# Where the column sums of the degree step are added: between the degree chains or behind each block's scaled features

## The chip, the cores and the metric

One core of one Trainium2 chip runs the whole program. The time is the device time of one execution in microseconds (us); the kernel before took 1014.25 us (median of 3 runs, 1013.65 to 1015.14). Besides these there is one execution taken by the hardware profiler, from which all durations below come.

## The reference, cut to what matters

```python
def _gcn_norm_dense(adj):                 # adj is 4096 x 4096, f32
    A = adj + jnp.eye(n)
    deg = A.sum(axis=1)
    d = jnp.where(deg > 0, rsqrt(deg), 0.0)
    return d[:, None] * A * d[None, :]
An = _gcn_norm_dense(adj)
h = relu(An @ (x @ W1) + b1)              # first aggregation
out = An @ (h @ W2) + b2                  # second aggregation
x = layernorm(x + out)
# then a two-head graph attention under the mask (adj > 0) | eye, ELUs, layernorms
```

`deg` of a row of `adj` is needed before that row's features can be scaled, and the scaled features are what the first aggregation multiplies. The change touches nothing but how `deg` is summed.

## The kernel before, in words

The 4096 rows are 32 blocks of 128 (`B = 32`). In the first aggregation, block b of the transposed matrix (128 x 4096, `adjT`) is loaded into one of four buffers (`colbuf`, `RING = 4`), and TensorE multiplies it by the block's scaled features `stat` into all eight PSUM banks: 16 matmul records to a block. A corner (blocks 0 to 15, columns 0 to 511; `corner`) is loaded once at the start and held, so that these blocks load 3584 columns and the first four blocks' degrees are known early.

The degree of block b has two parts. What lies in columns of blocks not yet loaded is loaded as rows of `adj` (`rowbuf`, two buffers) and summed by ScalarE (L597, one or two pieces, the sum is read out by a second record of L597). What lies in blocks already loaded comes out of `colacc`, a running sum over the loaded blocks: VectorE adds each loaded block onto it, GpSimd sums it over the partitions (L485), and VectorE picks this block's column out of it.

VectorE's program runs per block b (L879 to L939), strictly in this order:

- **own(b)**, L888: adds the 128 columns of block b in buffer b-1 onto `colacc` (blocks 4 and up). GpSimd's L485 waits for it.
- L892 to L896: waits for L485, picks the diagonal, sums it, adds 1.
- **add(b)**, L860 to L862 (`add_rest`): adds the columns behind block b of buffer b-1 onto `colacc`; 3584 columns for blocks 2 and 3, 3456 for block 4, 128 fewer for each later one. Block 1's is a copy.
- **deg(b)**, L903 or L906: adds ScalarE's row sum to the column part; L909; ScalarE's square root (L600); five small instructions to `d`.
- **stat(b)**, L931 and L932: adds the identity into the loaded block, scales the features. TensorE's block b waits for L932.
- L933, L937: the reciprocal and a diagonal for GpSimd's second sum (L478).

add(b) stands in front of deg(b) in blocks 1 to 16 (`HB2 = 16`) and behind L937 in blocks 17 to 30. For blocks 0 to 3 there is no own(b): L865 sums the second half of the corner for one block (128 columns x 8 held rows) and L872 adds the first half's sum, which one large L865 made ahead of all blocks.

The queues around it: SP issues the row load of block b once the row sum of b-2 is there (L372 to L374), and the load of `colbuf` b once TensorE is done with block b-4 (L376) and add(b-3) has read that buffer (L378). ScalarE's row sums and square roots stand in one order: the row sum of b+1 comes behind the square root of b.

Of the kernel before, what the change touches and what calls it, by code (L numbers as in the profile page):

```python
# [21 lines left out]
ALU = mybir.AluOpType  # L22
ACT = mybir.ActivationFunctionType
AX_X = mybir.AxisListType.X

P = 128
# [39 lines left out]
def build(nc, t, out):  # L66
    N, C = t["adj"].shape[0], t["W1"].shape[0]
    K = (t["weights"].shape[1] - C - 6) // (3 * C + 2)
    B = N // P
# [9 lines left out]
    CB, CR = BPG, B // 2  # L79
    CP = 2  # L80
# [6 lines left out]
    with ctx:  # L87
        block_scope = ctx

        def sb(name, shape, dtype, scope=None):  # L90
            return (scope or block_scope).enter_context(nc.sbuf_tensor(name, shape, dtype))

        def sem(name):
            return block_scope.enter_context(nc.semaphore(name))
# [43 lines left out]
        Rrow = sb("Rrow", [P, 2, WIDE], F32)  # L138
# [33 lines left out]
        colacc = xT0  # L172
# [12 lines left out]
        corner_part = Rrow[:, 0, 0:CB * P]  # L185
# [6 lines left out]
        corner = sb("corner", [P, CR, CB * P], F32, held)  # L192
# [17 lines left out]
        def sems(names):  # L210
            return [sem(name) for name in names.split()]
# [5 lines left out]
        corner_summed = sem("corner_summed")  # L217
# [10 lines left out]
        own_ready, colown_done, colacc_done, colrow_ready, colpart_step = sems(  # L228
            "own_ready colown_done colacc_done colrow_ready colpart_step")
# [49 lines left out]
        def cols(k, n=P):  # L279
            return slice(k * n, (k + 1) * n)  # L280
# [16 lines left out]
        def row_parts(b):  # L297

            from_block = CR if b < CB else b
            lo, mid = from_block * P, (from_block + (B - from_block) // 2) * P  # L300
            return [(lo, mid), (mid, N)] if N - lo >= N // 4 else [(lo, N)]

        HB2 = B // 2
# [26 lines left out]
        def late(n):  # L330

            if n < AHEAD:
                return rowbuf[:, n, :], ROUNDS * RING + AHEAD + RING + n
            return colbuf[:, n - AHEAD, :], ROUNDS * RING + AHEAD + n - AHEAD
# [506 lines left out]
        def _(v):  # L841
# [10 lines left out]
            def add_rest(b):  # L852

                before, rest = (b - 1) % RING, slice(max(b + 1, CB) * P, N)
                if b < CB:
                    v.wait_ge(near_loaded[before], 16 * ((b - 1) // RING + 1))
                if b <= HB2:
                    v.wait_ge(col_loaded[before], 16 * ((b - 1) // RING + 1))
                if b == 1:
                    v.tensor_copy(colacc[:, rest], colbuf[:, before, rest]).then_inc(colacc_done, 1)  # L860
                else:
                    v.tensor_tensor(colacc[:, rest], colacc[:, rest], colbuf[:, before, rest], ALU.add).then_inc(colacc_done, 1)  # L862

            def over_corner(out, rows, columns, done):
                v.tensor_reduce(out, corner[:, rows, columns].rearrange("p j n -> p n j"), AX_X, ALU.add).then_inc(done, 1)  # L865

            def corner_sums(b):

                own = cols(b)
                over_corner(colacc[:, own], slice(CR // CP, CR), own, corner_summed)  # L870
                v.wait_ge(corner_summed, b + 2)
                v.tensor_tensor(colacc[:, own], colacc[:, own], corner_part[:, own], ALU.add).then_inc(colown_done, 1)  # L872

            v.wait_ge(corner_loaded[0], 16)
            over_corner(corner_part[:, :], slice(0, CR // CP), slice(0, CB * P), corner_summed)
            v.wait_ge(xw_done, NG)
            v.wait_ge(corner_loaded[1], 16)
            corner_sums(0)
            for b in range(B):  # L879
                u = b % RING  # L880
                before, own = (b - 1) % RING, cols(b)
                if b >= CB:
                    if b == CB:
                        v.wait_ge(near_loaded[before], 16 * ((b - 1) // RING + 1))
                    if b == HB2:
                        v.wait_ge(col_loaded[before], 16 * ((b - 1) // RING + 1))
                    v.wait_ge(colacc_done, b - 1)
                    v.tensor_tensor(colacc[:, own], colacc[:, own], colbuf[:, before, own], ALU.add).then_inc(colown_done, 1)  # L888
                elif b + 1 < CB:
                    corner_sums(b + 1)  # L890
                v.wait_ge(colrow_ready, b + 1)
                v.tensor_tensor(colown[:, :], colrow[:, b % 2, :], ident[:, :], ALU.mult).then_inc(colpart_step, 1)  # L892
                v.wait_ge(colpart_step, 3 * b + 1)
                v.tensor_reduce(colpart[:, :], colown[:, :], AX_X, ALU.add).then_inc(colpart_step, 1)
                v.wait_ge(colpart_step, 3 * b + 2)
                v.tensor_scalar(colpart[:, :], colpart[:, :], 1.0, None, ALU.add).then_inc(colpart_step, 1)  # L896
                if 1 <= b <= HB2:
                    add_rest(b)
                v.wait_ge(colpart_step, 3 * b + 3)
                parts = row_parts(b)  # L900
                v.wait_ge(rowsum_done, b + (1 + ROW_CREDIT))
                if len(parts) == 2:
                    v.scalar_tensor_tensor(out=small[:, 0:1], in0=rowpart[:, b % 2, 0:1], scalar=colpart[:, :],  # L903
                                           in1=rowpart[:, b % 2, 1:2], op0=ALU.add, op1=ALU.add).then_inc(deg_step, 1)
                else:
                    v.tensor_scalar(small[:, 0:1], rowpart[:, b % 2, 0:1], colpart[:, :], None, ALU.add).then_inc(deg_step, 1)  # L906
                v.wait_ge(deg_step, b * DS + 1)

                v.tensor_scalar(small[:, 1:2], small[:, 0:1], TINY, None, ALU.max).then_inc(deg_ready, 1)  # L909
                v.tensor_scalar(small[:, 2:3], small[:, 0:1], 0.0, TINY, ALU.is_gt, ALU.add).then_inc(deg_step, 1)  # L910
                v.wait_ge(deg_step, b * DS + 2)
                v.wait_ge(root_ready, b + 1)
                d = d_all[:, b:b + 1]
                v.reciprocal(small[:, 4:5], small[:, 3:4]).then_inc(deg_step, 1)
                v.wait_ge(deg_step, b * DS + 3)
                v.scalar_tensor_tensor(out=small[:, 6:7], in0=small[:, 4:5], scalar=small[:, 1:2], in1=small[:, 4:5],
                                       op0=ALU.mult, op1=ALU.mult).then_inc(deg_step, 1)
                v.wait_ge(deg_step, b * DS + 4)
                v.tensor_scalar(small[:, 7:8], small[:, 6:7], -0.5, 1.5, ALU.mult, ALU.add).then_inc(deg_step, 1)
                v.wait_ge(deg_step, b * DS + 5)  # L920
                v.scalar_tensor_tensor(out=d, in0=small[:, 4:5], scalar=small[:, 7:8], in1=small[:, 2:3],
                                       op0=ALU.mult, op1=ALU.mult).then_inc(deg_step, 1)
                v.wait_ge(deg_step, b * DS + 6)
                v.wait_ge(pe_block, b + 1)
                v.wait_ge(xw_ready, b // RING + 1)
                if b < CB:
                    own = corner[:, b, cols(b)]
                else:
                    v.wait_ge(near_loaded[u], 16 * (b // RING + 1))
                    own = colbuf[:, u, cols(b)]  # L930
                v.tensor_tensor(own, own, ident[:, :], ALU.add)  # L931
                v.tensor_scalar(stat[:, u, :], xw_g[:, b, :], d, None, ALU.mult).then_inc(stat_ready, 1)  # L932
                v.reciprocal(dinv_all[:, b:b + 1], d).then_inc(deg_step, 1)  # L933
                v.wait_ge(deg_step, b * DS + 7)
                if b >= RING:
                    v.wait_ge(dinv_ready, b - RING + 1)
                v.tensor_scalar(diag[:, u, :], ident[:, :], dinv_all[:, b:b + 1], None, ALU.mult).then_inc(diag_ready, 1)  # L937
                if HB2 < b < B - 1:
                    add_rest(b)  # L939
            v.tensor_tensor(d2_all[:, :], d_all[:, :], d_all[:, :], ALU.mult).then_inc(mix_step, 1)  # L940
            v.wait_ge(consts, 16)
# [75 lines left out]
            for n in range(LATE):  # L1017
                block, b = late(n)
# [772 lines left out]
```

## Time and profile before

| what | value |
|---|---|
| median of 3 runs | 1014.25 us |
| the profiled execution | 1012.49 us, of which 1010.7 us are its span |
| first aggregation (first to last block on TensorE) | 28.78 to about 268 us of the span |
| TensorE busy over the span | 962.5 us (95%) |
| VectorE busy over the span | 742.2 us (73%) |
| granted TensorE clock, mean | 0.985 |
| loads of `colbuf` (1024 KB), median from issue to landing | 15.7 us |

The page says that TensorE is busy nearly all the time. A view of windows gives the same by stage, with the share of the DMA engines; the view of waits says who was waited for; a timeline gives single instructions with start, duration and, in brackets, idle time of the engine before it and who ended it.

### The profile page before, as it was taken

Reading aid. Unit: us, or ns where it says so; the run is one execution under the profiler, and the core shown is the slowest. Engines: PE = TensorE matmul, PEld = TensorE weight load, DVE = VectorE, ACT = ScalarE, POOL = GpSimd, SP = SyncE. Lnnn points to the kernel's source line nnn. Section 1 sums busy time; section 2 is a strip of 40 time slices with the busy share of each in tenths; the row PEclk is TensorE's granted clock in tenths of the full one; section 3 lists DMA queues with packets and bytes.
Section 4 is the critical chain, followed back from the end, with each engine's and each line's share of the span. In section 5 each row is a group of like instructions: output and inputs, shape, how many; then the busy total and the mean of one; then the engine's idle time right before and its main releaser. Section 6 shows DMA issues by size and latency. Waiting matters only on the chain. (4 is left out here: it accounts for less than half of the span.)

```text
span 1010.7 us, 9258 instructions
## 1 busy us (share of the span) xinstructions
PE 962.5 (95%) x2491; PEld 455.4 (45%) x2492; DVE 742.2 (73%) x1321; ACT 485.5 (48%) x756; POOL 193.0 (19%) x194
## 2 busy tenths in 40 slices
PE   4888999999999999999999999999999999999993
PEld 3333344444644444444655454444444444444541
DVE  4977777765657434428788677888779998988977
ACT  3244433221200000000098769777776888978774
POOL 0322233233159000005600001000000101010013
PEclk9899999999999999999999999999999999999997
DMA  9999999999399999992322222323223232323211
GB/s 363 415 418 418 418 416 417 415 416 392 146 359 395 381 379 381 378 379 123 112 74 74 93 73 72 95 62 105 62 63 92 85 105 85 103 68 100 84 52 42
DMA packets 71377, 220.08 MB, mean 218 GB/s; under 512 B 5350, under 2 KB 44838, under 8 KB 61222
## 3 DMA queue, kind: packets, MB, share of 16 engines
q1 hardware_dynamic: 67360, 205.87, 53.9%
q10 hardware_dynamic: 3974, 13.73, 3.4%
q8 instruction: 15, 0.25, 0.1%
q14 instruction: 28, 0.23, 0.1%
HBM read 199.63 MB, written 19.96 MB: 217 GB/s over the span
## 5 line engine op out<-in xcount | busy, mean ns | idle before, releaser
L1493 PE MATMUL ps<-T,Yw 128*128 128x512 f32 x1024 | 444.3, 593 | 0.7 <-DVE T L1140 0.6
L1493 PE MATMUL ps<-colbuf,stat 128*128 128x512 f32 x800 | 349.2, 595 | 0.0
L1166 DVE SCALAR_TENSOR_TENSOR T<-T,mring 128x2048 f32<-128x2048 f32 x125 | 286.0, 2288 | 63.3 <-ACT T L678 62.4
L678 ACT ACTIVATE T<-Rrow,small,ratio 128x1024 f32<-128x1024 f32 x250 | 294.8, 1232 | 62.7 <-PE ps L1493 62.4
L1493 PEld LDWEIGHTS ps<-T,Yw 128*128 128x128 f32 x1024 | 194.2, 190 | 237.1 <-issue 229.6
L1493 PEld LDWEIGHTS ps<-colbuf,stat 128*128 128x128 f32 x800 | 152.5, 191 | 191.1 <-issue 191.1
L597 ACT ACTIVATE W<-W 128x1024 f32<-128x1024 f32 (+13 forms) x57 | 61.6, 1081 | 63.4 <-DMA W<-in_adj 62.6
L615 ACT ACTIVATE stat<-xw_g 128x128 f32 x20 | 6.2, 309 | 158.8 <-PE ps L1493 152.2
L539 POOL TENSOR_SCALAR rs<-sumsq 128x4 f32<-128x4 f32 x14 | 14.8, 1056 | 323.2 <-ACT squares L725 323.2
L994 DVE TENSOR_SCALAR mtile<-colbuf 128x4096 uint8<-128x4096 f32 x28 | 66.7, 2384 | 13.0 <-DMA mask<-mtile 11.7
L485 POOL PARTITION_ALL_REDUCE Rrow<-W x32 | 36.1, 1128 | 163.9 <-DVE W L888 139.3
L990 DVE TENSOR_TENSOR colbuf<-colbuf,ident 128x128 f32 (+1 forms) x24 | 7.0, 290 | 79.5 <-DMA colbuf<-in_adjT 79.5
L862 DVE TENSOR_TENSOR W<-W,colbuf 128x3584 f32<-128x3584 f32 (+27 forms) x29 | 62.2, 2146 | 0.0
L1493 PE MATMUL ps<-colbuf,xw_g 128*128 128x512 f32 x128 | 57.5, 593 | 0.0
L600 ACT ACTIVATE small<-small 128x1 f32<-128x1 f32 x32 | 6.5, 203 | 93.6 <-DVE small L909 93.6
L892 DVE TENSOR_TENSOR Rrow<-Rrow,ident 128x128 f32<-128x128 f32 x32 | 18.4, 576 | 33.6 <-POOL Rrow L485 33.6
L478 POOL PARTITION_ALL_REDUCE W<-diag x32 | 36.6, 1143 | 13.1 <-DVE diag L937 13.1
L1493 PE MATMUL ps<-corner,stat 128*128 x32 | 18.6, 664 | 19.9 <-DVE stat L932 19.8
L1493 PEld LDWEIGHTS ps<-colbuf,xw_g 128*128 128x128 f32 x128 | 23.8, 190 | 27.3 <-issue 26.8
L1493 PE MATMUL ps<-mixed,numS 128*128 128x257 f32 (+1 forms) x128 | 32.2, 397 | 3.1 <-DVE A L1229 2.4
L1493 PEld LDWEIGHTS ps<-mixed,numS 128*128 128x128 f32 x128 | 25.2, 199 | 14.4 <-issue 9.9
L1493 PE MATMUL ps<-W,xw_g 128*128 128x512 f32 x64 | 29.2, 596 | 0.0
(202 smaller groups left out, 705.4 us busy)
## 6 DMA issues: line engine op xcount, KB each, us to landing
colbuf<-in_adjT SPq DMA_DIRECT2D x48, 1024.0 KB, 15.7
colbuf<-in_adjT SPq DMA_DIRECT2D x24, 2048.0 KB, 10.3
mring<-mask SPq DMA_DIRECT2D x128, 256.0 KB, 2.7
mask<-mtile ACTq DMA_DIRECT2D x26, 512.0 KB, 10.1
colbuf<-in_adjT SPq DMA_DIRECT2D x16, 768.0 KB, 15.2
W<-in_adjT SPq DMA_DIRECT2D x4, 2048.0 KB, 10.5
W<-in_adj SPq DMA_DIRECT2D x12, 512.0 KB, 12.3
Rrow<-s_src SPq DMA_DIRECT2D x9, 512.0 KB, 4.1
```

Of the source, the lines that this page charges most:

```text
L478: pool.partition_all_reduce(dinv_row[:, cols(b)], diag[:, b % RING, :], P, bass.bass_isa.ReduceOp.add)\
L485: pool.partition_all_reduce(colrow[:, b % 2, :], colacc[:, cols(b)], P, bass.bass_isa.ReduceOp.add)\
L539: pool.tensor_scalar(rs[:, half_of(part)], sumsq[:, half_of(part)], 1.0 / C, LN_EPS, ALU.mult, ALU.add)\
L597: last = act.activation(row, row, ACT.Copy, accum_out=rowpart[:, b % 2, part:part + 1])
L600: act.activation(small[:, 3:4], small[:, 1:2], ACT.Sqrt).then_inc(root_ready, 1)
L678: last = act.activation(T[:, c % TS, j, :], Rrow[:, g % 2, :], ACT.Relu, scale=ratio[:, c * JB + j:c * JB + j + 1], bias=small[:, 8:9])
L862: v.tensor_tensor(colacc[:, rest], colacc[:, rest], colbuf[:, before, rest], ALU.add).then_inc(colacc_done, 1)
L892: v.tensor_tensor(colown[:, :], colrow[:, b % 2, :], ident[:, :], ALU.mult).then_inc(colpart_step, 1)
L990: v.tensor_tensor(own, own, ident[:, :], ALU.add).then_inc(own_ready, 1)
L994: v.tensor_scalar(mtile[:, tile, :], block, 0.0, None, ALU.is_gt).then_inc(tile_step, 1)
L1166: v.scalar_tensor_tensor(out=tile, in0=tile, scalar=1.0, in1=mring[:, c % TS, :, :].rearrange("p b n -> p (b n)"), op0=ALU.add, op1=ALU.mu ...
L1493: return pe.matmul(*args, skip_group_check=True, **kw)
```

## The change

For blocks 1 to 16, add(b) moves from its place between L896 and deg(b) to the end of the block, behind L937, as blocks 17 to 30 have it. The held corner is summed ahead of all blocks by halving: 8 held rows x 512 columns become 4, 2 and 1 by three additions of 2048, 1024 and 512 columns, once for each half of the corner, and four additions of 128 columns put the halves together. The strided sums of L865 and the L872 inside blocks 0 to 2 go.

```diff
-            v.wait_ge(corner_loaded[0], 16)
-            over_corner(corner_part[:, :], slice(0, CR // CP), slice(0, CB * P), corner_summed)
+            halve(Rrow[:, :, :].rearrange("p s n -> p (s n)"), 0, corner_part)
             v.wait_ge(xw_done, NG)
             v.wait_ge(corner_loaded[1], 16)
-            corner_sums(0)
+            halve(colacc[:, N // 2:N], 1, colacc[:, 0:CW])
+            for b in range(CB):
+                v.tensor_tensor(colacc[:, cols(b)], colacc[:, cols(b)], corner_part[:, cols(b)], ALU.add).then_inc(colown_done, 1)
             for b in range(B):
...
-                elif b + 1 < CB:
-                    corner_sums(b + 1)
                 v.wait_ge(colrow_ready, b + 1)
...
-                if 1 <= b <= HB2:
-                    add_rest(b)
                 v.wait_ge(colpart_step, 3 * b + 3)
...
-                if HB2 < b < B - 1:
+                if 1 <= b < B - 1:
                     add_rest(b)
```

```diff
+            def halve(scratch, k, out):
+                row0, wide = k * (CR // CP), CR // CP // 2
+                a = corner[:, row0:row0 + wide, :].rearrange("p j n -> p (j n)")
+                b = corner[:, row0 + wide:row0 + 2 * wide, :].rearrange("p j n -> p (j n)")
+                v.tensor_tensor(scratch[:, 0:4 * CW], a, b, ALU.add).then_inc(corner_summed, 1)
+                v.wait_ge(corner_summed, 3 * k + 1)
+                v.tensor_tensor(scratch[:, 0:2 * CW], scratch[:, 0:2 * CW], scratch[:, 2 * CW:4 * CW], ALU.add)\
+                    .then_inc(corner_summed, 1)
+                v.wait_ge(corner_summed, 3 * k + 2)
+                v.tensor_tensor(out, scratch[:, 0:CW], scratch[:, CW:2 * CW], ALU.add).then_inc(corner_summed, 1)
+                v.wait_ge(corner_summed, 3 * k + 3)
```

## Rows read from the trace of the kernel before

**Rows 1.** The page: busy time, share of the span, instructions of each engine
```profile
PE 962.5 (95%) x2491; PEld 455.4 (45%) x2492; DVE 742.2 (73%) x1321; ACT 485.5 (48%) x756; POOL 193.0 (19%) x194
```
**Rows 2.** Two windows: length, busy time of each engine, granted clock, DMA share, GB/s
```profile
60.00:70.00 10.00, 7.82 (x18) 3.42 (x19) 7.93 (x22) 4.74 (x8) 2.28 (x3) 1.00 1.02 422
210.00:220.00 10.00, 10.00 (x24) 4.37 (x23) 7.59 (x31) 1.34 (x4) 2.41 (x3) 1.00 1.02 421
```
**Rows 3.** Waits from 0 to 260 us: us in total, times, longest
```profile
DVE Rrow L892 <- POOL Rrow L485: 33.6, 28, 1.2
...
PE ps L1493 <- DVE stat L932: 19.8, 12, 11.0
...
DVE small L906 <- ACT W L597: 0.6, 1, 0.6
```
**Rows 4.** Timeline of PE, first matmuls of blocks 4, 16 and 20: start, duration
```profile
60.82 1.12 PE L1493 MATMUL ps<-corner,stat 128*128 x2 [1.25 <-DVE stat L932]
...
153.91 1.12 PE L1493 MATMUL ps<-colbuf,stat 128*128 128x512 f32 x2
...
181.47 1.02 PE L1493 MATMUL ps<-colbuf,stat 128*128 128x512 f32 x2
```
**Rows 5.** Timeline of DVE, block 5: own(5), add(5), deg(5), own(6)
```profile
60.98 0.28 DVE L888 TENSOR_TENSOR W<-W,colbuf 128x128 f32<-128x128 f32 x1
...
63.51 3.62 DVE L862 TENSOR_TENSOR W<-W,colbuf 128x3328 f32<-128x3328 f32 x1
67.05 0.21 DVE L903 SCALAR_TENSOR_TENSOR small<-rowpart,colpart 128x1 f32<-128x1 f32 x1
...
69.47 0.28 DVE L888 TENSOR_TENSOR W<-W,colbuf 128x128 f32<-128x128 f32 x1
```
**Rows 6.** Timeline of DVE, block 24: own(24), add(24) at the end, own(25)
```profile
201.56 0.29 DVE L888 TENSOR_TENSOR W<-W,colbuf 128x128 f32<-128x128 f32 x1
...
206.65 1.08 DVE L862 TENSOR_TENSOR W<-W,colbuf 128x896 f32<-128x896 f32 x1
207.76 0.29 DVE L888 TENSOR_TENSOR W<-W,colbuf 128x128 f32<-128x128 f32 x1
```
**Rows 7.** Groups of L862 by form: add(4) and add(16), mean ns after the comma
```profile
L862 DVE TENSOR_TENSOR W<-W,colbuf 128x3456 f32<-128x3456 f32 x1 | 3.7, 3748 | 0.0
...
L862 DVE TENSOR_TENSOR W<-W,colbuf 128x1920 f32<-128x1920 f32 x1 | 2.1, 2148 | 0.0
```
**Rows 8.** Timeline of DVE: the corner's sums ahead of block 0
```profile
14.29 7.16 DVE L865 TENSOR_REDUCE Rrow<-corner 128x512 f32<-128x4096 f32 x1 [12.86 <-DMA corner<-in_adjT]
21.38 1.92 DVE L865 TENSOR_REDUCE W<-corner 128x128 f32<-128x1024 f32 x1
```
**Rows 9.** Timeline of DVE: deg(4), deg(17), stat(20) with the instruction ahead of it
```profile
58.55 0.21 DVE L903 SCALAR_TENSOR_TENSOR small<-rowpart,colpart 128x1 f32<-128x1 f32 x1
...
156.73 0.22 DVE L903 SCALAR_TENSOR_TENSOR small<-rowpart,colpart 128x1 f32<-128x1 f32 x1
...
179.68 0.29 DVE L931 TENSOR_TENSOR colbuf<-colbuf,ident 128x128 f32<-128x128 f32 x1 [0.31 <-DVE d_all L921]
179.89 0.28 DVE L932 TENSOR_SCALAR stat<-xw_g,d_all 128x128 f32<-128x128 f32 x1
```
**Rows 10.** Timeline of ACT: end of the row sums of blocks 1, 2 and 4
```profile
30.09 0.19 ACT L597 ACTIVATION_READ_ACCUMULATOR W<-W 128x1 f32 x1
...
37.03 0.19 ACT L597 ACTIVATION_READ_ACCUMULATOR W<-W 128x1 f32 x1
...
52.65 1.70 ACT L597 ACTIVATE W<-W 128x1792 f32<-128x1792 f32 x1 [0.41 <-DMA W<-in_adj]
54.25 0.19 ACT L597 ACTIVATION_READ_ACCUMULATOR W<-W 128x1 f32 x1
```
**Rows 11.** Waits of the SP queue from 0 to 260 us: us in total, times, longest
```profile
SPq L374 <- ACT W L597: 166.2, 30, 7.5
...
SPq L380 <- PE ps L1493: 5.1, 4, 1.8
```

More of the change, by code:

```diff
@@ L862, in add_rest @@
                     v.tensor_tensor(colacc[:, rest], colacc[:, rest], colbuf[:, before, rest], ALU.add).then_inc(colacc_done, 1)
[L864 to L872, printed above, removed]
+            CW = CB * P
+            def halve(scratch, k, out):
[9 more added lines that the diff above has]
+                v.wait_ge(corner_summed, 3 * k + 3)
             v.wait_ge(corner_loaded[0], 16)
-            over_corner(corner_part[:, :], slice(0, CR // CP), slice(0, CB * P), corner_summed)
+            halve(Rrow[:, :, :].rearrange("p s n -> p (s n)"), 0, corner_part)
             v.wait_ge(xw_done, NG)
             v.wait_ge(corner_loaded[1], 16)
-            corner_sums(0)
+            halve(colacc[:, N // 2:N], 1, colacc[:, 0:CW])
+            for b in range(CB):
+                v.tensor_tensor(colacc[:, cols(b)], colacc[:, cols(b)], corner_part[:, cols(b)], ALU.add).then_inc(colown_done, 1)
             for b in range(B):
```

## The prediction

> **What bounds the kernel now.** I read the page first, then the windows of the first 260 us, then the waits, then timelines of single engines. The page puts TensorE at 95% of the span [rows 1]; whatever moves TensorE's end of the first aggregation moves all that follows, since TensorE hardly waits behind it. So the question is only when TensorE leaves the first aggregation.
>
> Inside it three things run at nearly one pace. The DMA engines are full in the windows at 60 and at 210 us (share 1.02 in both) [rows 2], and they take requests in the order of issue; so a row or a block lands when all bytes ahead of it have landed, and no earlier release of a buffer brings it forward. TensorE is busy 7.82 of 10 us at 60 us and 10.00 of 10 at 210 us [rows 2]: early on it waits for stat(b), 12 times and 19.8 us in all, of which 11.0 is the start [rows 3]; later it is behind its own work. From 153.91 (block 16) on it doesn't stop; from there to 181.47 (block 20) are four blocks, 6.89 us each [rows 4]. VectorE between the two never waits for data but once (0.6 us); its only steady wait is GpSimd's sum, 1.2 us a block [rows 3], which is part of its own chain. So VectorE's program is a serial chain, and blocks 4 to 16 come out at its pace.
>
> How far may VectorE be late before TensorE feels it? stat(20) ends at 179.89 + 0.28 = 180.17, TensorE starts block 20 at 181.47 [rows 4, 9]: 1.30 us later. Where TensorE waits for VectorE it starts about 0.14 us behind stat, so the free lag is 1.16 us. Block 20 is the tightest of those behind block 16.
>
> **The change part by part: the corner.** It removes 7.16 us ahead of all blocks and a sum of 1.92 us for each of four blocks [rows 8], with a small addition behind each. It adds two rounds of halving. L862 is the same kind of addition: between 3456 and 1920 columns it goes from 3.748 to 2.148 us [rows 7], 1.04 us per 1000 columns and 0.15 fixed. So 2048, 1024 and 512 columns cost 2.28 + 1.22 + 0.68 = 4.2 us a round, an estimate from that slope. The first round then ends at 14.29 + 4.3 = 18.6; the second half of the corner lands by 21.38 at the latest, as L865 did not wait there [rows 8]. My value is 19.6 (VectorE would then be idle about 1 us). The second round ends at 23.9, and block 0 comes out where it did. What is gained is the 2 us for each of blocks 1 to 3.
>
> But these blocks then run into the landings. The row sum of block 1 ends at 30.09 + 0.19 = 30.28 and that of block 2 at 37.22 [rows 10], so deg(1) is at 30.4 and deg(2) at 37.3. Behind deg(2) come 2.4 us to the end of the block, add(2) with 3.9, 0.8 to deg(3) at about 44.5; then 2.4, add(3) with 3.9, own(4), GpSimd and the column part (2.65): VectorE is ready for deg(4) at 53.5. ScalarE's second piece for block 4 starts at 52.65 when its row lands, and ends at 54.25 + 0.19 = 54.44 [rows 10]. So **deg(4) is at 54.54** instead of 58.55 [rows 9], set by the DMA queue, with 1 us of slack for all that I have estimated so far: halving at twice my price would change nothing.
>
> **The change part by part: add(b) behind the block.** 4.01 us of lead at block 4 look like a gain, but 3.75 of them are add(4), which now stands behind deg(4) and ahead of deg(5). What remains is 0.26 us. From there on a block's length is read from two rows. With the addition in the middle, own(5) to own(6) take 69.47 - 60.98 = 8.49 us with an add of 3.62 [rows 5]: 4.87 us and the add. With the addition at the end, own(24) to own(25) take 207.76 - 201.56 = 6.20 with an add of 1.08 [rows 6]: 5.12 us and the add. So the new order costs **0.25 us a block**. Where it comes from is in the same rows: deg(5) at 67.05 starts 0.08 us before the add recorded at 63.51 + 3.62 = 67.13 has ended, as it needs nothing of it [rows 5], whereas own(25) needs the add's result and starts 0.03 us behind its end at 207.73 [rows 6]; 0.11 there, as much again because the wait for L896 no longer lies under the add, and the rest in the change of place.
>
> The sum to deg(17): 54.54, thirteen blocks (4 to 16) at 5.12 = 66.56, and thirteen adds from 3.748 to 2.148 in equal steps, mean 2.948 [rows 7] = 38.33. That is **159.43, against 156.73** before [rows 9]: VectorE is 2.70 us later. (Before, the same stretch had twelve cycles at 4.87, the adds 5 to 16 and a block without an add.) Row sums don't limit this: in blocks 5 to 16 VectorE comes after ScalarE, as it does now.
>
> Blocks 17 to 31 are unchanged, so stat stays 2.70 us late there, at stat(20) too. TensorE's free lag takes 1.16 of it: 2.70 - 1.16 = **1.54 us later on TensorE**, and from block 20 on to the end nothing gives it back, since TensorE runs through. The 0.31 us in front of stat(20) [rows 9] has no cause that I can see; if it doesn't come back, the lag there is 0.27 more and the sum 1.3. The earlier stat of blocks 4 to 12 (up to 4 us) lets TensorE start these earlier, but it then waits in later ones: by block 16 it waits for stat again, and the lead is gone.
>
> **Queues.** No transfer is added or moved. SP's load of block b into `colbuf` now waits for an add(b-3) that comes at the end of its block. SP's waits are nearly all on row sums (166.2 us in 30) and 5.1 us on TensorE, none on VectorE [rows 11]. The add ends 2.65 us before the next deg, and the row sum at most about 4 us before it; with 0.9 us for issuing the row ahead, the new wait is up to 0.4 us per block. Behind it stand only SP's next loads, and a load lands some 15 us after its issue while the DMA engines stay at a share of 1.02 [rows 2], so there is always work in hand. I cost it at nothing; without that cover it would be 0.4 us per late block. GpSimd and ScalarE get the same work at the same places of the cycle.
>
> **Rivals.** (a) *The wait behind the add costs more than in blocks 17 and up*, where adds are shorter and the program around them is the same only in the source. Each 0.1 us per block is 1.3 us by block 17. It decides from 0.04 us on: 2.0 us in the end. The lower end is my 0.25; the upper is an idle of 0.31 us as the one in front of L931 [rows 9] in each block in place of 0.03, which is 13 x 0.28 = 3.6 more, 5.1 us in all. At 0.1 us it gives 1.54 + 1.3 = 2.8 us: 1017.1. For it: thirteen blocks multiply any small error. Against it: rows 6 is no single case; the timeline repeats that cycle from block 17 to block 26, with the one idle.
>
> (b) *No bubble*: the moved add costs what it did, 4.87 a block. Then deg(17) is at 159.43 - 13 x 0.25 = 156.18, 0.55 us earlier than now. TensorE at block 20 would be bound by stat(20) 0.55 us earlier, and gain 1.16 + 0.55 = 1.7 us: 1012.5. More isn't to be had, as the landings come next. What speaks against it is rows 5 beside rows 6. The Trainium skill has a rule for this case (VectorE: DVE Perf Modes, "The DRAIN you can't avoid"): behind every VectorE operation the pipe is flushed before the next starts, and eight copies took the same time with a semaphore after each as with one after the last. By that rule the wait behind the add costs nothing, which is this rival, 1012.5. The trace doesn't agree: an independent instruction starts 0.08 us before the add's recorded end, a dependent one 0.03 us behind it [rows 5, 6].
>
> (c) *Nothing is seen*: the delay stays within TensorE's lag, because the idle at block 20 is gone and the bubble is half as large (0.12 a block): 2.70 - 1.6 = 1.1 late against 1.43, so 0 us, 1014.2.
>
> **How the numbers follow.** The profiled execution took 1012.49 us, 1.8 less than the median of 1014.25; its span is 1010.7. By the sum it would be 1014.0. On the scale of the medians the forecast is 1014.25 + 1.54 = **1015.8 us**. 0.2% of this time is 2.0 us, about what a measurement of this kernel can tell from no change; so the forecast, though slower, counts as within. Chances: forecast 0.52 (own range 1014.6 to 1016.2), all within 0.2%; (a) 0.30, slower; (b) 0.10, of which 0.04 beyond 0.2%, as 1.7 us is near it; (c) 0.08, of which 0.02 on the fast side. So faster 0.06, within 0.2% 0.64, slower 0.30. The range goes from 1013.0, which leaves out most of (b), to 1018.4, which leaves out the upper third of (a).
>
> **What would show it.** deg(4) at 54.5; own-to-own cycles of 5.12 us and the add in blocks 4 to 16; deg(17) near 159.4; TensorE without an idle wait before blocks 1 to 5, then waiting for stat in blocks 6 to 20 instead of up to 14; block 20 starting near 183.0. A cycle of 4.9 and the add would show (b), 5.2 or more (a). I am wrong if row 4 lands earlier than 52.6 (then the DMA queue was not full), if TensorE's waits end at block 14, or if something behind the first aggregation takes up 1.5 us.

## The result

The changed kernel takes 1017.24 us (median of 20 runs, 1014.75 to 1021.56) against 1015.26 us for the kernel before, run anew beside it (median of 20, 1012.49 to 1017.38). The ratio is **1.0023, 95% interval 1.0014 to 1.0032**: 2.3 us slower, 1.4 to 3.3. (The ratio is not the quotient of the two medians, which differ by 1.98 us.) Forecast were 1015.8 us, 1.54 us over a median of 1014.25 from 3 runs.

The stretch that the change touches came out nearly as worked out. DVE of the changed kernel, timeline: deg(4), own(5), add(5), own(6), then deg(17) and stat(20) (L906 is now deg, L895 own, L935 stat):

```profile
54.57 0.22 DVE L906 SCALAR_TENSOR_TENSOR small<-rowpart,colpart 128x1 f32<-128x1 f32 x1 [0.33 <-ACT W L597]
...
60.79 0.29 DVE L895 TENSOR_TENSOR W<-W,colbuf 128x128 f32<-128x128 f32 x1
...
65.88 3.62 DVE L862 TENSOR_TENSOR W<-W,colbuf 128x3328 f32<-128x3328 f32 x1
69.53 0.29 DVE L895 TENSOR_TENSOR W<-W,colbuf 128x128 f32<-128x128 f32 x1
...
159.65 0.22 DVE L906 SCALAR_TENSOR_TENSOR small<-rowpart,colpart 128x1 f32<-128x1 f32 x1
...
182.60 0.29 DVE L934 TENSOR_TENSOR colbuf<-colbuf,ident 128x128 f32<-128x128 f32 x1 [0.31 <-DVE d_all L924]
182.81 0.28 DVE L935 TENSOR_SCALAR stat<-xw_g,d_all 128x128 f32<-128x128 f32 x1
```

deg(4) waits 0.33 us for the row sum: it is set by the landing, at 54.57. own(5) to own(6) take 69.53 - 60.79 = 8.74 us with an add of 3.62: 5.12 us and the add, where rows 5 have 4.87 for the same block. deg(17) is at 159.65, 2.92 us behind rows 9. The idle of 0.31 us in front of stat(20) has come again at the same block.

PE of the changed kernel, timeline: the first matmuls of blocks 6, 15, 16 and 20, and the first product of the next step (`weights,hT`, from `times_w2`). I take it as the mark for the end of the aggregation, though a few matmuls of the last block still stand between these products:

```profile
74.46 1.12 PE L1496 MATMUL ps<-corner,stat 128*128 x2 [1.21 <-DVE stat L935]
...
147.16 1.12 PE L1496 MATMUL ps<-corner,stat 128*128 x2 [0.41 <-DVE stat L935]
...
154.63 5.84 PE L1496 MATMUL ps<-colbuf,stat 128*128 128x512 f32 x13 [0.35 <-DVE stat L935]
...
183.23 0.69 PE L1496 MATMUL ps<-colbuf,stat 128*128 128x512 f32 x1
...
261.44 1.10 PE L1496 MATMUL ps<-weights,hT 128*128 128x128 f32 x8
```

and the same mark in the kernel before:

```profile
259.58 1.11 PE L1493 MATMUL ps<-weights,hT 128*128 128x128 f32 x8
```

Behind its start TensorE runs without an idle wait through block 5, then waits for stat from block 6 to 20 (from block 17 on for less than 0.3 us), where it did so from block 4 to 14 before. Block 20 starts at 183.23 instead of 181.47 [rows 4], 0.14 us behind its stat, and the aggregation ends **1.86 us later**. The DMA engines are as full as before, in the windows of rows 2:

```profile
60.00:70.00 10.00, 10.00 (x24) 4.37 (x23) 7.97 (x18) 4.73 (x8) 2.21 (x3) 1.00 1.01 418
210.00:220.00 10.00, 10.00 (x25) 4.50 (x24) 6.70 (x24) 1.36 (x5) 4.26 (x4) 1.00 1.02 420
```

The two profiled spans, 1010.7 and 1016.1 us, differ by 5.4 us, far more. 1.9 of it is the aggregation; the rest lies behind it, and further profiles below show as much without the change.

### The profile page after: what moved, and what is told of

Read it like the earlier page. It is cut to its first block and busy times, and to the rows that moved or that the text cites. A ratio compares the mean times of both kernels' runs of the same rounds, so it can differ in the third digit from the quotient of the medians.

```text
span 1016.1 us, 9259 instructions
## 1 busy us (share of the span) xinstructions
PE 965.9 (95%) x2491; PEld 457.4 (45%) x2492; DVE 736.2 (72%) x1322; ACT 486.6 (48%) x756; POOL 191.4 (19%) x194
## 5 line engine op out<-in xcount | busy, mean ns | idle before, releaser
L862 DVE TENSOR_TENSOR W<-W,colbuf 128x3584 f32<-128x3584 f32 (+27 forms) x29 | 62.3, 2147 | 0.0
L478 POOL PARTITION_ALL_REDUCE W<-diag x32 | 41.9, 1308 | 9.9 <-DVE diag L940 9.9
```

The source lines that it names most:

```text
L478: pool.partition_all_reduce(dinv_row[:, cols(b)], diag[:, b % RING, :], P, bass.bass_isa.ReduceOp.add)\
```

## The experiments

Six other kernels ran, one of them twice, and the kernel before and the changed one were profiled a second time. In the table, deg and the end of the aggregation are read from the timelines, the cycle is own to own less the add, in a block between 5 and 16 without an idle; the end is against 259.58. e5, e6 and e7 ran once each (1019.57, 1018.96 and 1015.21 us, beside one run of the kernel before at 1014.81), which is too little for a ratio.

| kernel | deg(4) | cycle | deg(17) | end of aggregation | ratio to before (95%) |
|---|---|---|---|---|---|
| before | 58.55 | 4.88 | 156.73 | 259.58 | |
| before, second profile | 58.42 | 4.88 | 156.62 | -0.10 | |
| changed | 54.57 | 5.13 | 159.65 | +1.86 | 1.0023 (1.0014 to 1.0032) |
| e4 changed, again | 54.66 | 5.12 | 159.74 | +1.95 | 1.0041 (1.0025 to 1.0057) |
| e1 corner alone | 54.96 | 4.88 | 155.85 | -1.52 | 0.9986 (0.9972 to 1.0000) |
| e9 corner alone, again | 54.71 | 4.87 | 155.76 | -1.54 | 0.9991 (0.9975 to 1.0007) |
| e8 corner, late adds moved | 54.60 | 4.87 | 155.68 | -1.74 | 0.9987 (0.9972 to 1.0002) |
| e2 move alone | 55.56 | 5.13 | 160.94 | +3.15 | 1.0046 (1.0030 to 1.0062) |
| e3 add directly behind stat | 54.45 | 5.00 | 157.82 | -0.35 | 1.0007 (0.9992 to 1.0021) |
| e5 before, one wait more | 58.95 | 5.00 | 158.66 | +1.93 | |
| e6 changed, first half twice | 55.27 | 5.13 | 160.57 | +2.50 | |

**The two parts of the change, each alone.** e1 keeps the halving and puts the adds back; e2 keeps the adds at the end and puts the strided sums back.

```diff
 e1, against the changed kernel
+                if 1 <= b <= HB2:
+                    add_rest(b)
                 v.wait_ge(colpart_step, 3 * b + 3)
...
-                if 1 <= b < B - 1:
+                if HB2 < b < B - 1:
                     add_rest(b)
```

```diff
 e2, against the kernel before
-                if 1 <= b <= HB2:
-                    add_rest(b)
                 v.wait_ge(colpart_step, 3 * b + 3)
...
-                if HB2 < b < B - 1:
+                if 1 <= b < B - 1:
                     add_rest(b)
```

> The corner is summed by halving as in the changed kernel, but add(b) of blocks 1 to 16 stays between the column part and deg(b). Theory (the move costs 0.25 us a block of VectorE's chain, the corner gives back about 3.5 us by block 4): deg(4) near 55.0 us, cycles of 4.87 us and the add, so VectorE meets the landing of the rows from about block 10 on; deg(17) near 155.8 us against 156.73 before; TensorE's block 20 about 2 us earlier than before, and the whole about 1.8 to 2.1 us faster than before (ratio 0.998). Rival (the halving is what makes the changed kernel slower, by late starts of the first blocks): as slow as the changed kernel, 1.9 us slower than before.

> The corner is summed as before by the strided sums, but add(b) of blocks 1 to 16 stands behind the block. Theory: deg(4) near 55.5 us (not set by the landing any more), deg(17) near 160.6 us, TensorE's block 20 about 2.8 us later than before, the whole 2.8 us slower (ratio 1.0028). Rival (the halving is at fault): as before, ratio 1.000.

e1 came out as the theory had it: the corner by itself is a gain, 1.52 us at the end of the aggregation (1.8 to 2.1 were expected), not what makes the changed kernel slower. Block 20 starts 2.03 us earlier, as expected; then deg(21) waits 0.65 us for its row sum, and block 21 starts only 1.62 us earlier. Its DVE, timeline, shows own(10), add(10) in the middle, deg(10) and own(11), and further on deg(17) with the wait that now holds it:

```profile
98.78 0.29 DVE L895 TENSOR_TENSOR W<-W,colbuf 128x128 f32<-128x128 f32 x1
...
101.31 2.95 DVE L862 TENSOR_TENSOR W<-W,colbuf 128x2688 f32<-128x2688 f32 x1
104.18 0.22 DVE L908 SCALAR_TENSOR_TENSOR small<-rowpart,colpart 128x1 f32<-128x1 f32 x1
...
106.62 0.29 DVE L895 TENSOR_TENSOR W<-W,colbuf 128x128 f32<-128x128 f32 x1
...
155.85 0.22 DVE L908 SCALAR_TENSOR_TENSOR small<-rowpart,colpart 128x1 f32<-128x1 f32 x1 [1.49 <-ACT W L597]
```

deg(17) waits 1.49 us for ScalarE's row sum, and ACT shows why, the second piece of the row having just landed:

```profile
154.60 1.06 ACT L597 ACTIVATE W<-W 128x1024 f32<-128x1024 f32 x1 [0.21 <-DMA W<-in_adj]
155.56 0.19 ACT L597 ACTIVATION_READ_ACCUMULATOR W<-W 128x1 f32 x1
```

So the lead of the corner (3.6 us at deg(4), still 3.3 at deg(14)) is 0.9 us at deg(17): the landings take the rest, from block 15 on and not from block 10 on, as expected. e2 has its deg(4) 1.0 us later than the changed kernel, and every later block by 1.0 to 1.3 us: 3.15 us at the end. The two parts alone, -1.52 and +3.15, add up to 1.63 where both together give 1.86; they needn't add exactly, as the landings cap the gain. The ratios stand in the same order as the ends of the aggregation, e2's interval reaching from 3.0 to 6.3 us.

**Is it the dependent start?** e3 moves each add, those of blocks 17 to 30 too, a few instructions forward, so that the reciprocal and the diagonal, which need nothing of it, follow it. e5 leaves the kernel before as it is and only makes deg(b) wait for the add in front of it.

```diff
 e3, against the changed kernel
                 v.tensor_scalar(stat[:, u, :], xw_g[:, b, :], d, None, ALU.mult).then_inc(stat_ready, 1)
+                if 1 <= b < B - 1:
+                    add_rest(b)
...
-                if 1 <= b < B - 1:
-                    add_rest(b)
```

```diff
 e5, against the kernel before
                 if 1 <= b <= HB2:
                     add_rest(b)
+                    v.wait_ge(colacc_done, b)
```

> The changed kernel with add(b) directly behind stat(b), in front of the reciprocal and the diagonal, for blocks 1 to 30: same instructions, but what follows the add needs nothing of it, and own(b+1) stands three places behind it. Theory (a dependent instruction pays 0.11 us behind the add's end): cycles of 5.01 us and the add, deg(17) near 158.2 us, TensorE's block 20 within 0.2 us of the kernel before, ratio 1.000. Rival (VectorE flushes behind every instruction, a wait costs nothing extra, the time goes somewhere else): as the changed kernel, cycles of 5.12 us and the add, 1.9 us slower than before.

> The kernel before with one wait more: deg(b) of blocks 1 to 16 waits for add(b), which stands right in front of it; nothing else is changed. Theory (0.11 us for a dependent start): cycles of 4.98 us and the add in blocks 5 to 16 instead of 4.87, deg(17) near 158.5 us, TensorE's block 20 about 0.6 us later. Rival (a semaphore behind an operation costs nothing, the pipe is flushed anyway): cycles of 4.87 us and deg(17) at 156.7 us.

DVE of e3, timeline: own(10), deg(10), add(10), own(11).

```profile
102.32 0.29 DVE L895 TENSOR_TENSOR W<-W,colbuf 128x128 f32<-128x128 f32 x1
...
104.97 0.22 DVE L906 SCALAR_TENSOR_TENSOR small<-rowpart,colpart 128x1 f32<-128x1 f32 x1
...
107.01 2.95 DVE L862 TENSOR_TENSOR W<-W,colbuf 128x2688 f32<-128x2688 f32 x1
...
110.27 0.28 DVE L895 TENSOR_TENSOR W<-W,colbuf 128x128 f32<-128x128 f32 x1
```

110.27 - 102.32 - 2.95 = 5.00 us: the same instructions in another order save 0.12 us a block, deg(17) comes 1.83 us earlier than in the changed kernel, and the end of the aggregation 2.2 us (the 0.4 beyond deg(17) come from the adds of blocks 17 to 19, which e3 moves as well). DVE of e5, the same block: own(10), add(10), deg(10), own(11).

```profile
103.16 0.29 DVE L888 TENSOR_TENSOR W<-W,colbuf 128x128 f32<-128x128 f32 x1
...
105.69 2.95 DVE L862 TENSOR_TENSOR W<-W,colbuf 128x2688 f32<-128x2688 f32 x1
108.67 0.22 DVE L904 SCALAR_TENSOR_TENSOR small<-rowpart,colpart 128x1 f32<-128x1 f32 x1
...
111.11 0.28 DVE L888 TENSOR_TENSOR W<-W,colbuf 128x128 f32<-128x128 f32 x1
```

deg(10) starts at 108.67, 0.03 us behind the add's end (108.64), where rows 5 have it 0.08 ahead; the cycle is 111.11 - 103.16 - 2.95 = 5.00. One wait, with nothing moved, costs 0.12 us a block and 1.93 us at deg(17). The rival that a semaphore is free here is out. The Trainium skill (VectorE: DVE Perf Modes, "The DRAIN you can't avoid") has from eight copies that "the semaphore costs nothing extra here"; behind these adds the trace doesn't agree.

That is half of the 0.25 us. e3 keeps the other half (5.00 against 4.88), and the rows of block 5 show it: in the changed kernel deg(5) waits for the instruction in front of it and starts 0.19 us behind its start, where in the kernel before the add stood there, needed nothing of it and started 0.07 us behind (at 63.51 [rows 5]). Changed kernel first, then the kernel before; this half was read from rows and not tried by itself:

```profile
63.26 0.15 DVE L901 TENSOR_SCALAR colpart<-colpart 128x1 f32<-128x1 f32 x1
63.45 0.22 DVE L906 SCALAR_TENSOR_TENSOR small<-rowpart,colpart 128x1 f32<-128x1 f32 x1
```
```profile
63.44 0.15 DVE L896 TENSOR_SCALAR colpart<-colpart 128x1 f32<-128x1 f32 x1
```

My expectation for e5 missed TensorE by far, though: +1.93 us at the end where I wrote 0.6. I had taken the free lag of block 20 off the delay. But in the kernel before TensorE has no lag at blocks 14 to 16, where it starts 0.14 us behind stat; a delay that is already there by block 16, as in e5, passes whole. In the changed kernel deg(16) is only 0.72 us late (152.37 against 151.65), and the larger part of the delay arises at block 17, where the lag is 2.0 us; TensorE's blocks 16 to 20 start 0.72, 0.96, 1.24, 1.39 and 1.76 us late. So the lag counts for the changed kernel, and not in general.

**How much does the start weigh?** e6 sums the first half of the corner twice.

```diff
 e6, against the changed kernel (cut: inside halve the last argument, turn, takes the place of k in the waits)
-            halve(Rrow[:, :, :].rearrange("p s n -> p (s n)"), 0, corner_part)
+            for again in range(2):
+                halve(Rrow[:, :, :].rearrange("p s n -> p (s n)"), 0, corner_part, again)
...
```

> The changed kernel with the first half of the corner summed twice, 4.2 us more of VectorE ahead of all blocks, of which 1.2 us lie in an idle time. Theory (deg(4) is set by the landing of row block 4, with about 1 us of slack by block 4 and more before): deg(0) 3.1 us later, deg(4) near 55.4 us instead of 54.57, TensorE's block 20 at most 0.8 us later than in the changed kernel. Rival (the chain from the start decides): all blocks 3.1 us later.

deg(0) is 3.0 us later (29.84), deg(4) 0.70 and the end of the aggregation 0.64 us later than in the changed kernel. Most of a delay at the start is lost in waits for the rows of blocks 1 to 4, as the theory had it, but not all.

**Is more to be had from the chain?** e8 is e1 with the adds of blocks 17 to 30 directly behind stat, e9 is e1 once more.

> The corner by halving, add(b) of blocks 1 to 16 in the middle as before, and add(b) of blocks 17 to 30 directly behind stat(b). VectorE's chain gets 0.12 us shorter in each of blocks 17 to 30. Theory (with the corner's gain VectorE is held by the landing of the rows around block 17, so a shorter chain gives nothing there): TensorE's block 20 at 179.4 and block 31 within 0.3 us of 255.5 us as in the kernel with the corner alone, ratio to before 0.998 to 0.999. Rival (the chain still sets it): block 31 up to 0.5 us earlier by block 20 and up to 1.5 us by block 30.

> The corner alone again, beside the one above on the same chip, for a narrower interval and a second profile. Theory: block 31 of TensorE at 255.5 us, 1.5 us earlier than before, ratio to before 0.9985.

e8 ends the aggregation 0.20 us ahead of e9, and its deg(17) waits 1.52 us for the row sum as e9's waits 1.55. At block 21, where e9's deg waits 0.72 us for its row sum, e8's stat waits 0.73 us for the landing of its block of `colbuf`. A shorter chain gives nearly nothing there: with the corner's gain the landings hold it. Of the kernels tried, e1 (with e9) and e8 are ahead of the changed kernel clear of the intervals. Against the kernel before, their profiles are 1.5 to 1.7 us ahead in this stretch and their ratios 0.9 to 1.4 thousandths, with upper ends of 1.0000 to 1.0007: in line with the trace, but the times alone don't tell it from no change.

**Behind the aggregation.** e4 and e7 are second profiles.

> The changed kernel again, beside the three others on the same chip and with a second profile. Theory: TensorE's block 31 starts near 258.9 us, 1.85 us later than before; whole 1.9 to 2.3 us slower. The stretch of half clock at 505 us of the first profile, which costs about 3.2 us there, either comes again (then it belongs to this kernel's times) or not (then it comes by execution).

> The kernel before, for a second profile: does the stretch of half clock near 500 us that the changed kernel's profile has, and this kernel's first profile lacks, come here too? If it comes by execution, it may; the first aggregation should repeat within 0.2 us: deg(17) at 156.7, block 31 of TensorE at 257.0 us.

One window from 500 to 516 us (length, busy time of each engine, granted clock, DMA share, GB/s), of before, of before again (e7), of the changed kernel and of the changed kernel again (e4), in this order:

```profile
500.00:516.00 16.00, 15.94 (x85) 11.88 (x84) 12.77 (x46) 10.54 (x21) 4.46 (x11) 1.00 0.22 67
```
```profile
500.00:516.00 16.00, 16.00 (x83) 12.99 (x83) 11.30 (x46) 7.33 (x18) 5.60 (x12) 0.89 0.22 75
```
```profile
500.00:516.00 16.00, 16.00 (x75) 12.98 (x75) 10.29 (x43) 4.99 (x14) 5.63 (x12) 0.79 0.29 95
```
```profile
500.00:516.00 16.00, 16.00 (x84) 12.81 (x83) 10.94 (x47) 5.69 (x15) 5.61 (x12) 0.89 0.30 99
```

The granted clock has a stretch at half (1.2 of 2.4 GHz) in this window: none, one of 3.4 us, one of 6.8 us and one of 3.4 us. The same kernel differs from one profile to the next, the one before as well as the changed one, so the stretch belongs to the execution and not to the change. (A stretch of 3.4 us near 780 us is in all four.) Ahead of the fall, in the three that have it, TensorE was at full clock on the small products of this stage (128x4, in the two second profiles also the first of 128x256). What it costs is read between two of TensorE's products in this window, of `ident,mixed` and of `ident,st`, in the first profiles of before and of the changed kernel:

```profile
501.20 0.38 PE L1646 MATMUL ps<-ident,mixed 128*128 128x128 f32 x2
...
508.74 0.30 PE L1664 MATMUL ps<-ident,st 128*64 128x128 f32 x1
```
```profile
503.83 0.38 PE L1649 MATMUL ps<-ident,mixed 128*128 128x128 f32 x2
...
514.47 0.30 PE L1667 MATMUL ps<-ident,st 128*64 128x128 f32 x1
```

Between the two lie 7.5, 9.0, 10.6 and 9.0 us in the four profiles: 1.5 us for each 3.4 us at half clock. The second aggregation, from the mark at the end of the first to the first of these two, takes 241.6 and 243.5 us in the two profiles of before and 242.4 and 243.1 in those of the changed kernel. So 5.4 us between the two first profiles are 1.9 of the change, 0.8 in the second aggregation and 3.1 of the clock, less 0.3 at the end; the first profile of before was the fastest of its 20 runs above (1012.49).

The profiles of the other kernels say the same. In the four with the adds at the end of the block (changed, e4, e2, e6) the second aggregation takes 241.5 to 243.9 us, mean 242.7; in the six with the adds in the middle up to block 16 (before, e7, e1, e9, e8, e5) 241.6 to 243.5, mean 242.8; e3, with its own order, takes 243.3. So no further cost of the change is to be seen there. What stays open: e4's ratio has its lower end at 2.5 us, above the 1.95 us that its trace shows, and its medians differ by 2.6 us, from six runs; no profile shows where the rest would lie.

## Why the prediction was right, point by point

- **What bounds the kernel.** Right: full DMA engines, VectorE a serial chain, TensorE running through from the tightest block on. Row 4 landed as before; the lead at deg(4) was 3.98 us where 4.01 was forecast.
- **The corner.** deg(4) was forecast at 54.54 and is at 54.57. VectorE was idle 1.2 us for the second half of the corner, about as estimated. But the slack at deg(4) was 0.33 us and not 1: deg(3) came at 45.20 instead of 44.5, as it waited 0.58 us for a row sum that the prediction did not look up. So "halving at twice my price would change nothing" was too strong: with only the first round doubled, e6 shows 0.70 us at deg(4). Block 0 came 0.33 us later, not where it did.
- **The move.** The price of 0.25 us a block, read from rows 5 and 6, is what the cycles show (5.12 to 5.14), and e3 and e5 show about half of it by itself: 0.12 us for a dependent start. deg(17) was forecast at 159.43 and is at 159.65; 0.08 of the rest is one longer cycle at block 15.
- **TensorE's lag.** 1.54 us were forecast, 1.86 came. Of the missing 0.32 us, 0.22 are those of deg(17); the rest lies in block 20, where TensorE, having waited, took 6.96 us instead of 6.87 (in the kernel before block 16 did so). The way of working is borne out by e1 as well, on the other side: stat(20) is there 0.87 us earlier, and block 20 starts 0.87 + 1.16 = 2.03 us earlier. The step held because the delay at block 16 was small; e5 shows where it would not have.
- **The queues.** SP's new wait was costed at nothing, with up to 0.4 us a block. It is there, longer than I said, and costs nothing; SP's waits up to 260 us in the changed kernel:

```profile
SPq L374 <- ACT W L597: 158.6, 30, 7.6
SPq L380 <- PE ps L1496: 10.4, 6, 3.4
...
SPq L378 <- DVE W L862: 5.4, 13, 0.8
```

  5.4 us in 13 waits on the add, 0.8 us the longest, with the DMA engines at a share of 1.01 and 1.02 throughout.
- **The rivals.** (a), a dearer wait, did not come: the cycle is the one of blocks 17 and up, within 0.02 us but for block 15 (5.20). Its time of 1017.1 us is near the measured 1017.24 all the same, and the forecast's own range (to 1016.2) is not: 1.0 us of that is the kernel before, whose median was 1014.25 over 3 runs and is 1015.26 over 20. As a difference, 2.0 (medians) or 2.3 us (ratio) lie between the forecast's 1.54 and the 2.8 of (a); it is the cycles that decide, not the time. (b), no bubble, is refuted by the cycles of 5.12 us, and its rule by e5. (c), nothing seen, is refuted by the interval. The forecast, 0.15%, put the difference within 0.2%; by its middle (0.23%) it is beyond, and the interval (0.14 to 0.32%) holds both.

## What to carry to other kernels

Where a serial chain on one engine sets the pace, an instruction that the chain doesn't need at once belongs where independent work follows it: here the same add cost 0.12 us a block more where the next instruction waited for it, and a wait hidden under it was worth as much again. Before counting a lead, see what has only been moved behind it: of 4.0 us at block 4, 3.75 were the moved add. And a lag of the consumer absorbs a delay only if it is there at the block where the delay arises; at the block where the consumer has none, the delay passes whole.

## What the runs showed of the hardware that I had not expected

GpSimd's sum over the partitions takes 1.07 us where nothing stands against it. In the changed kernel it came to start just behind one of VectorE's long instructions twice. POOL, timeline:

```profile
32.92 2.78 POOL L478 PARTITION_ALL_REDUCE W<-diag  x1 [1.33 <-DVE diag L940]
...
39.87 4.64 POOL L478 PARTITION_ALL_REDUCE W<-diag  x1 [3.12 <-DVE diag L940]
```

and DVE, the copy add(1) and the two-input add(2):

```profile
32.74 2.02 DVE L860 COPY W<-colbuf 128x3584 f32<-128x3584 f32 x1
...
39.70 3.88 DVE L862 TENSOR_TENSOR W<-W,colbuf 128x3584 f32<-128x3584 f32 x1
```

The sum that began at 39.87 ended at 44.51, 0.93 us behind the end of the add (43.58): it seems to have stood still until the add was through. VectorE was not slowed (3.88 us, and 3.89 in the kernel before).

In the kernel before the sum came first beside the same two kinds of instruction, each of which started 0.54 us behind it. POOL and DVE:

```profile
31.31 2.80 POOL L485 PARTITION_ALL_REDUCE Rrow<-W  x1 [1.11 <-DVE W L872]
...
38.61 1.07 POOL L485 PARTITION_ALL_REDUCE Rrow<-W  x1 [1.14 <-DVE W L872]
```
```profile
31.85 2.03 DVE L860 COPY W<-colbuf 128x3584 f32<-128x3584 f32 x1
...
39.15 3.89 DVE L862 TENSOR_TENSOR W<-W,colbuf 128x3584 f32<-128x3584 f32 x1
```

Beside the add the sum took its 1.07 us. Beside the copy it took 2.80 us, to 0.23 us behind the copy's end (33.88), though it had started first, and the copy was not slowed (2.03 us). The Trainium skill (SBUF — State Buffer, "Who interferes with whom") says that a copy in a two-port mode contends with GpSimd, that an instruction with two SBUF inputs contends with a GpSimd one that reads SBUF, and that whoever issues first gets the shared port pair while the other blocks. For a GpSimd instruction that comes second the trace agrees; for one that comes ahead of the copy it doesn't. None of it cost time in the changed kernel, as the next sum of GpSimd wasn't due yet; from block 4 on the order of the cycle keeps the two apart.
